# Folding the epsilons, the floor of the lengths and the gated biases of a four-layer stack into other operations

## The diff under test

- The epsilon is no longer added by an operation. The statistics of a tile get three more columns, which the aggregate reads as one more group; they hold constants set once. The power then reads the variance directly.
- The floor of the squared lengths was a maximum with a constant. Now the sums are written beside a constant, 16 pairs of two, and a maximum is taken over each pair.
- The biases of the gated product (`b1`) were operands of ScalarE and VectorE. Now six matmuls for each tile and inner layer put them into PSUM ahead of the product, from the rows of the other biases. GELU and the product are one operation each over 384 columns, where they were three over 128.
- The first two biases were split into three bf16 parts by VectorE at the start. Now they stay in f32 on one row, and a matmul with a row of ones adds them. The small constants (`narrow`) are loaded first on the other queue.
- The orders of all engines, the PSUM banks and the filler table are new. The fillers are 199 before and 247 after, by the tables.

```diff
-BIASES = 1408
+BIASES = 2944          # "w10": 1408, "w11": 2176
@@ order of TensorE
-        0.112223103103201.2103.2113..03223031011222330301102231312021031310230203210120320101321230213002303
...
+        .1020332302121013112.1312.220..310300312120333200121231312021031301203201320102320101321230230103203
...
@@ order of VectorE
-        .22230032111.130.0213023110130022..11.3322.111...130320221..2.03303023.13.10102221333200031122033112
...
+        312..1312000012332203102110233.11..121211.22..3030...230.30320.31011.2221333200031122031312200133110
...
-        FIRST = ("w_src", "ctx_t0", "xin0", "w_first", "ctx_t1", "ctx_t2")
-        BESIDE = ("mask_all", "mask_f", "narrow", "first_bias", "xin1", "mask_i", "bias")
+        FIRST = ("narrow", "w_src", "ctx_t0", "xin0", "w_first", "ctx_t1", "ctx_t2")
+        BESIDE = ("mask_all", "first_bias", "mask_f", "xin1", "mask_i", "bias")
@@ GpSimd, inv_std
-                    tile(f"{n}_eps")
+                    tile(f"{n}_var")
...
-                    tt(rstd[:, s:s + 1], rstd[:, s:s + 1], minus_half[:, 0:1], ALU.pow).then_inc(*done(f"{n}_rstd"))
+                    tt(rstd[:, s:s + 1], mv[:, s, 1:2], minus_half[:, 0:1], ALU.pow).then_inc(*done(f"{n}_rstd"))
@@ ScalarE
-                    for c in range(FFC):
-                        n_op = a.activation(wide_b[:, s, c * P:c * P + P], ps(f"{n}_hid", BANK + c * P, P), ACT.Gelu,
-                                            bias=b_1[:, L, 1, c:c + 1])
-                    n_op.then_inc(*done(f"{n}_bent"))
+                    a.activation(wide_b[:, s, 0:FFC * P], ps(f"{n}_hid", BANK, FFC * P), ACT.Gelu
+                                 ).then_inc(*done(f"{n}_bent"))
@@ VectorE
+            v.memset(den_and_least[:, :, :, 1], 1e-24)
+            v.memset(stats[:, :, 12:14], 0.0)
+            v.memset(stats[:, :, 14:15], D * LN_EPS)
+            v.memset(stats_sum[:, :, 6:8], 0.0)
+            v.memset(stats_sum[:, :, 8:9], D * LN_EPS * LN_EPS / (1.0 + LN_EPS))
...
-                split = rows[0:3, 0:2 * D]
-                for k in range(2):
-                    v.tensor_copy(split, first_bias[:])
-                    v.drain()
-                    stt(first_bias[:], split, less[0:3, k:k + 1], first_bias[:], ALU.mult, ALU.add)
-                    v.drain()
-                v.tensor_copy(split, first_bias[:])
-                ready("split")
...
-                    v.bn_aggr(mv[:, s, :], stats[:, s, 0, :]).then_inc(*done(f"{n}_var"))
-
-                def above_zero(n, eps=LN_EPS):
-
-                    yield f"{n}_eps"
-                    tile(f"{n}_var")
-                    ts(rstd[:, s:s + 1], mv[:, s, 1:2], eps, None, ALU.add).then_inc(*done(f"{n}_eps"))
+                    v.bn_aggr(mv[:, s, :], sums).then_inc(*done(f"{n}_var"))
...
-                    v.tensor_reduce(den[:, s, :], wide_c[:, s, 0:2 * BANK].rearrange("p (g e) -> p g e", g=16),
+                    v.tensor_reduce(den_and_least[:, s, :, 0], wide_c[:, s, 0:2 * BANK].rearrange("p (g e) -> p g e", g=16),
                                     AX.X, ALU.add).then_inc(*done(f"{n}_den"))
                     yield f"{n}_floor"
                     tile(f"{n}_den")
-                    ts(den[:, s, :], den[:, s, :], 1e-24, None, ALU.max).then_inc(*done(f"{n}_floor"))
+                    v.tensor_reduce(den[:, s, :], den_and_least[:, s], AX.X, ALU.max).then_inc(*done(f"{n}_floor"))
...
-                    for c in range(FFC):
-                        part = slice(c * P, c * P + P)
-                        m = stt(wide_a[:, s, part], ps(f"{n}_hid", c * P, P), b_1[:, L, 0, c:c + 1],
-                                wide_b[:, s, part], ALU.add, ALU.mult)
-                    m.then_inc(*done(f"{n}_gated"))
+                    tt(wide_a[:, s, 0:FFC * P], ps(f"{n}_hid", 0, FFC * P), wide_b[:, s, 0:FFC * P], ALU.mult
+                       ).then_inc(*done(f"{n}_gated"))
@@ TensorE, the gated product
                     take(f"{n}_hid")
...
+                    for half in (1, 0):
+                        for c in range(FFC):
+                            mm(ps(f"{n}_hid", half * BANK + c * P, P), bias_rows(f"w1{L}", P, (half * FFC + c) * P),
+                               row_sel[:], start=(c == 0), stop=False)
...
                     tile(f"{n}_lts")
...
                             m = mm(ps(f"{n}_hid", half * BANK + c * P, P), w_1[:, L, half, c, :], ht[:, s, :],
-                                   start=True, stop=True)
+                                   start=False, stop=(c == FFC - 1))
@@ TensorE, keys and values of layer 0
-                mm(ps("l0a_kv", 0, D), row_sel[:], bias_rows("v"), start=False, stop=True).then_inc(*done("l0a_kv"))
+                mm(ps("l0a_kv", 0, D), ones[0:1, :], first_bias[0:1, 0:D], start=False, stop=True).then_inc(*done("l0a_kv"))
```

More of the change, by code:

```diff
@@ L49 @@
 BIAS_AT = {"v": 0, "out": 128, "ff0": 256, "ff1": 384, "in": 512, "proj": 640, "conv": 768,
-           "logit": 1280}
-BIASES = 1408
-NARROW = ("b_q", "b_k", "mask_col", "gate_in", "ln_g", "ln_b", "b_1", "g_res", "part16", "part8", "own",
+           "logit": 1280, "w10": 1408, "w11": 2176}
+BIASES = 2944
+NARROW = ("b_q", "b_k", "mask_col", "gate_in", "ln_g", "ln_b", "g_res", "part16", "part8", "own",
           "patch_row", "position", "less")
-WIDTH = {"b_q": 1, "b_k": 1, "mask_col": TILES, "gate_in": 8, "ln_g": 2, "ln_b": 2, "b_1": 4 * FFC, "g_res": 1, "part16": 4,
+WIDTH = {"b_q": 1, "b_k": 1, "mask_col": TILES, "gate_in": 8, "ln_g": 2, "ln_b": 2, "g_res": 1, "part16": 4,
          "part8": 4, "own": 2, "patch_row": 1, "position": HELD, "less": 2}
@@ L77 @@
     "dve": """
[L78 to L86, removed]
+        l0a_st l0a_var l0a_y l0a_k l0a_qs l0a_max l0a_sub l0a_inv l0a_o l0a_x l0f_st l0f_var l0f_y l0f0_den
+        l0f0_floor l0f0_turned l0f0_kn l0f0_max l0f0_sub l0f0_inv l0f0_o l0f0_y1 l0f0_st l0f0_var l0f0_y
+        l0f0_gated l0f0_x l0f1_den l0f1_floor l0f1_turned l0f1_kn l0f1_max l0f1_sub l0f1_inv l0f1_o l0f1_y1
+        l0f1_st l0f1_var l0f1_y l0f1_gated l0f1_x l1a_st l1a_var l1a_y l1a_x l1f_st l1f_var l1f_lgs l1f_top
+        l1f_mid l1f_rest l1f_sel l1f_w l1f_o l1f_x l2a_st l2a_var l2a_y l2a_max l2a_sub l2a_inv l2a_o l2a_x
+        l2f_st l2f_var l2f_y l2f_abs l2f_lim l2f_inv l2f_step l2f_pre l2g_abs l2g_lim l2g_inv l2g_step l2g_x
+        l3a_st l3a_var l3a_y l3a_part l3a0_max l3a0_sub l3a1_max l3a1_sub l3a_inv l3a_o l3a_x l3f_st l3f_var
+        l3f_y l3f_abs l3f_lim l3f_inv l3f_step l3f_q l3f_act l3g_abs l3g_lim l3g_inv l3g_step l3f_x
         """.split(),
@@ L111 @@
     "prep": """
-        split masked biases lens_f search count plug centred steps turn0 turn1 ends clipped0 clipped1 clipped2 clipped3
+        masked biases lens_f search count plug centred steps turn0 turn1 ends clipped0 clipped1 clipped2 clipped3
         """.split(),
@@ L129 @@
     "pe": """
-        0.112223103103201.2103.2113..03223031011222330301102231312021031310230203210120320101321230213002303
-        3211021031231021031032031023203021320132001120231201233112302031122030312120330113301021233010121102
-        031301103210213020231020123023023230203123132323310201323
+        .1020332302121013112.1312.220..310300312120333200121231312021031301203201320102320101321230230103203
+        3112020131230120130132030232103012023102310212013201233121323001122030132120330113301021233010121103
@@ L133 @@
+        201301102130213020231020123023023230203123132323301021323
         """,
     "act": """
-        ..011220331C21020..A..133230112112321302.233031C.002B013122031300230D11202103.123B211100322200AD3301
-        3321012302103302301021323012.01213021203132103212030113130102120330230121132010031111031202230300201
-        2223023233003213102321303213120323
+        1.200332110B212..3.1A..2C3D0103121230113222.03330102013122031.300230112.02130123D201110C32A202030133
+        320112302B013302301012230312012012312301.32103212030113130102120330230121132013011011012302230300210
@@ L138 @@
+        2223023230013233102321033213201323
         """,
     "dve": """
-        .22230032111.130.0213023110130022..11.3322.111...130320221..2.03303023.13.10102221333200031122033112
-        2001331110012.22220003010333312201031123221000233301132200113322100111331000020322233323010001020111
-        2212232010101012223233031210213101212102023023031311122212030302303131303220333301131212111121130320
-        2010201020201200101333233133303231310100123120232302003010112103132320323032001213222320301330001001
@@ L144 @@
-        000020211111112223222232022003333303333311211222213333301023
+        312..1312000012332203102110233.11..121211.22..3030...230.30320.31011.2221333200031122031312200133110
+        012.320220033103122013011322210002333011322001133220011133000120333222010003021112212230101120232301
+        3012023212101210120203331112232133032030131032203303111311212121213030102020100020111021333233303233
```

(178 more changed lines are left out.)

21 lines of the change are left out of this document (removed).

## The program it belongs to

```python
def _layernorm(x, axis=-1, eps=1e-05):
    m = jnp.mean(x, axis=axis, keepdims=True)
    v = jnp.var(x, axis=axis, keepdims=True)
    return (x - m) / jnp.sqrt(v + eps)

def l2norm(t):
    return t / jnp.clip(jnp.linalg.norm(t, axis=-1, keepdims=True), 1e-12)

def _layer(x, wqkv, qs, ksc, wo, lg, lb, w1, b1, w2, b2):
    h = shift_token(x)
    qkv = h @ wqkv
    q, k, v = jnp.split(qkv, 3, axis=-1)
    ...
    q = l2norm(q) * qs
    k = l2norm(k) * ksc
    q, k = rotary_xpos(q, k)
    o = local_attention(q, k, v)
    ...
    x = x + o @ wo
    h = shift_token(x)
    mu = h.mean(-1, keepdims=True)
    var = h.var(-1, keepdims=True)
    h = (h - mu) / jnp.sqrt(var + 1e-05) * lg + lb
    h = h @ w1 + b1                 # 128 -> 2 x 341
    a, g = jnp.split(h, 2, axis=-1)
    h = a * jax.nn.gelu(g, approximate=False)
    x = x + h @ w2 + b2
    return x
```

## The kernel as it stood

| | |
|---|---|
| time, median of 2 runs | 240.91 us (239.96 to 241.85) |
| profiled execution, its own time | 242.79 us |
| its span on the slowest core | 241.1 us (cores: 231.0 to 241.1) |
| TensorE busy | 203.3 us, 84% |
| VectorE busy | 184.4 us, 76% |
| ScalarE busy | 129.1 us, 54% |
| GpSimd busy | 87.2 us, 36% |
| chain that ended last | TensorE 53%, VectorE 30%, issue 7%, ScalarE 6%, DMA 2% |
| floor of the lengths (L1235) in that chain | 2.7% |
| transfer of the first biases in that chain | 2% |
| GELU of the gated half, 24 pieces (L913, ScalarE) | 7.1 us busy, 366 ns each |

### Its profile

How to read it: one execution, slowest core, us unless ns; L and a number is a source line. 1 busy time by engine, 2 the same in 40 slices (tenths; PEclk the granted TensorE clock), 3 DMA queues, 4 the chain that set the end, 5 groups by cost and what they waited for, 6 DMA issues and landing times.

```text
span 241.1 us, 5749 instructions; the slowest of 8 cores (231.0 to 241.1 us)
## 1 busy us (share of the span) xinstructions
PE 203.3 (84%) x2159; PEld 144.2 (60%) x2159; DVE 184.4 (76%) x564; ACT 129.1 (54%) x278; POOL 87.2 (36%) x161
## 2 busy tenths in 40 slices
PE   8499639898858998989769999787777899899994
PEld 6276427754426888854548898655455657565343
DVE  1565423799998677499977787999988897984873
ACT  2033134445555655786547364337676787685274
POOL 2169300555777502649787021431132310011200
PEclk9859955999967999999999999999977999999999
DMA  5508992000065000000210002500047400000001
GB/s 103 153 5 232 300 351 71 0 3 0 1 149 160 5 3 0 0 3 0 57 33 4 3 1 75 196 0 1 3 87 171 94 0 4 3 3 0 0 3 44
DMA packets 18602, 13.99 MB, mean 58 GB/s; under 512 B 12228, under 2 KB 16011, under 8 KB 18447
## 3 DMA queue, kind: packets, MB, share of 16 engines
q1 hardware_dynamic: 17871, 13.40, 20.3%
q10 hardware_dynamic: 704, 0.24, 0.6%
HBM read 12.18 MB, written 0.27 MB: 52 GB/s over the span
## 4 chain that ended last, share of the span: by engine, by line
PE 53%; DVE 30%; issue 7%; ACT 6%; DMA 2%; ACTq 1%; DVEq 0%
PE ps_all L1515 7%; PE ps_all L1495 5%; PE ps_all L1852 5%; PE ps_all L1659 4%; DVE den L1231 4%; DVE wide_b L1245 3%; PE ps_all L1641 3%; PE ps_all L1564 3%; DVE mx L1177 3%; DVE den L1235 3%; PE ps_all L1507 2%; DMA first_bias<-in_bias 2%; PE ps_all L1803 2%; PE ps_all L1605 2%; PE ps_all L1668 2%
## 5 line engine op out<-in xcount | busy, mean ns | idle before, releaser
L612 POOL TENSOR_TENSOR rstd<-rstd,minus_half 128x1 f32<-128x1 f32 x40 | 22.3, 559 | 71.7 <-DVE rstd L1155 71.3
L1495 PE MATMUL ps_all<-still 128*128 128x256 bf16 x199 | 35.4, 308 | 3.8 <-POOL still L615 1.1
L1495 PEld LDWEIGHTS ps_all<-still 128*128 128x128 bf16 x199 | 21.1, 110 | 17.3 <-issue 5.0
L1177 DVE TENSOR_REDUCE mx<-ps_all 128x8 f32<-128x512 f32 (+1 forms) x24 | 20.7, 865 | 9.3 <-PE ps_all L1552 4.6
L612 POOL TENSOR_TENSOR wide_a<-wide_a,wide_b 128x512 f32<-128x512 f32 x16 | 22.3, 1410 | 8.2 <-DVE wide_b L1245 8.2
L859 ACT COPY wide_a<-ps_all 128x512 f32<-128x512 f32 (+1 forms) x24 | 17.0, 728 | 13.7 <-PE ps_all L1515 9.1
L1515 PE MATMUL ps_all<-ident,wide_b 128*128 128x128 f32 x128 | 19.6, 288 | 0.9 <-ACT wide_b L875 0.5
L875 ACT ACTIVATE wide_b<-wide_b 128x512 f32<-128x512 f32 (+1 forms) x20 | 14.3, 716 | 6.7 <-DVE wide_b L1180 6.6
L859 ACT COPY wide_c<-ps_all 128x128 f32<-128x128 f32 (+2 forms) x24 | 11.7, 496 | 11.3 <-PE ps_all L1515 7.3
L1591 PE MATMUL ps_all<-w_qkv,qt 128*128 128x512 f32 x32 | 15.4, 604 | 2.5 <-ACT qt L883 1.9
L1515 PEld LDWEIGHTS ps_all<-ident,wide_b 128*128 128x128 f32 x128 | 14.8, 147 | 2.6 <-DVE wide_b L1192 0.6
(11 more groups left out here) (247 smaller groups left out, 518.0 us busy)
## 6 DMA issues: line engine op xcount, KB each, us to landing
w_qkv<-in_w_qkv SPq DMA_DIRECT2D x2, 768.0 KB, 10.4
w<-in_w SPq DMA_DIRECT2D x3, 384.0 KB, 9.6
raw<-in_tern SPq DMA_DIRECT2D x1, 1024.0 KB, 14.1
wide_c<-wide_c SPq DMA_DIRECT2D x16, 64.0 KB, 2.1
wide_a<-in_k SPq DMA_DIRECT2D x4, 256.0 KB, 2.6
wide_a<-in_k SPq DMA_DIRECT2D x8, 128.0 KB, 3.3
v_pad<-in_v SPq DMA_DIRECT2D x8, 128.0 KB, 3.4
conv_rep<-in_conv_w SPq DMA_DIRECT2D x1, 768.0 KB, 4.4
```

What stands on the lines that cost most here:

```text
L612: return gp.tensor_tensor(o, a, b, op)
L1177: v.tensor_reduce(most, of, AX.X, ALU.max).then_inc(*done(f"{n}_max"))
L1495: mm(ps_all[:, bank, 0:STILL], still[:, 0:P], still[:], start=True, stop=True)
```

## Expected

VectorE was taken to bound layer 0's two query and key preparation stages, TensorE most of the chain elsewhere. 5.0 + 2.9 + 1.5 + 1.5 - 3.5 = 7.4 us off 240.9 gave 233.5 us, range 227 to 240.

## Timing with the edit

Slower: a run takes 0.6% more time than it did.

| | before | changed |
|---|---|---|
| time, median | 241.50 us (42 runs) | 243.50 us (43 runs) |
| ratio to before | | 1.006, 95% interval 1.0038 to 1.0082 |
| profiled execution, its own time | 242.79 us | 241.26 us |
| its span on the slowest core | 241.1 us | 239.4 us |
| TensorE / VectorE busy in that span | 203.3 / 184.4 us | 210.6 / 172.0 us |

A forecast was written before the change was run, and what follows sets the result against it.

The forecast's parts named there:

- The floor of the lengths: VectorE, layer 0 query and key preparation: eight long maxima at an estimated 0.2 us each give back 5.0 us.
- the epsilons: VectorE: 40 epsilon operations, 5.8 us, go; perhaps half on the path, counted as 2.9 us saved.
- the gated product and GELU: Gated product from 24 x 343 ns to 8 of about 0.55 us, GELU shorter too: 1.5 us saved.
- the split at the start: Split of the first biases leaves the start, where the chain passes through its transfer: about 1.5 us saved.
- cost on TensorE: 48 bias matmuls (10.6 us busy) and more fillers (8.5 us), mostly hidden: 3.5 us charged together.
- The four terms: Savings of 2.9 us on epsilons, 1.5 us on gated product and GELU, 1.5 us on the split; 3.5 us TensorE cost.
- the 48 more of them: Fillers rise from 199 to 247, 8.5 us meant for gaps; charged within 3.5 us shared with the bias matmuls.
- strongest way to the other side: Outside the two full VectorE stages TensorE, 84% busy, is the limit: about 245 us; no chance of its own given.
- The rival that I named: TensorE as true limit, bias matmuls and fillers half on the path: about 245 us; no chance of its own given.
- Its first half: With TensorE the limit outside the two full VectorE stages, only the floor's 5.0 us come through.
- Its second half: On TensorE, bias matmuls and fillers, 19 us, land on the path by half.

## Review

### Why the prediction was wrong

The forecast was 233.5 us, 3% faster, from operations taken off VectorE. The kernel got 0.6% slower: 243.5 against 241.5 us.

**The main cause is one turn of ScalarE.** The change also reordered the turns (the fixed order of stages of each engine), and the new order puts the tanh of the gates between two exponentials of layer 0's attention. They need different table sets, so two loads of 1.28 us stand on the path at 33.4 and 35.5 us, TensorE waits 2.3 us for the exponential, and afterwards its clock is at half on six of eight cores from 42 to 54 us, while it works off layer 0's output products and the first query and key products. With that one turn moved to the front, the changed kernel took 0.985 of the time before (interval 0.979 to 0.991) instead of 1.006. With every turn left alone and only the table set of the exponentials chosen so that it also holds tanh, it took 236.7 us against 241.1 (medians). With the new operations in the turns, banks and fillers of before, moving the tanh late took the ratio from 0.984 to 1.017. Both directions show it: the late tanh costs 2 to 3%, 5 to 8 us. Old and new turns are otherwise alike with the new operations: 0.984 and 0.985.

That is more than the 2.6 us of the loads. In the profiled executions the exponential behind the tanh starts 4.0 us after the copy ahead of it with the tanh late, and 1.1 us with it early. From that exponential to the first squares of the inner layers it then takes 20.5 to 21.5 us on the six cores with a clock of 0.50 from 42 to 54 us, and 16.0 and 16.5 us on the two with 0.72; with the tanh early it takes 13.7 us on the three cores with 1.00 and 19.4 us on the one with 0.50. So on a core that keeps its clock with the tanh early and loses it with the tanh late, the wait costs 2.9 us and the clock some 7 us. The granted clock, a mean over all cores and the whole span of the runs compared, was 0.954 in the changed kernel and 0.984 with the tanh early. The missing share is time at the lower level, twice over, so with the mean spans of the slowest cores it is 2 x 0.046 x 240.8 = 22 us a core against 2 x 0.016 x 235.2 = 7.5 us. Work of TensorE takes twice as long at the lower level, so by this estimate 14.5 us less of it are worth up to about 7 us where TensorE sets the pace. As the slowest core decides, and one core still loses its clock with the tanh early, the kernel's time falls by less than wait and clock together; how those 5 to 8 us divide was not separated.

The Trainium skill, "ScalarE: Activation LUTs", section "Table sets: the hidden batching unit", says to batch calls by set and that an exponential and a tanh from one set need one load. The run with the shared set bears this out. Its section "What ACT_TABLE_LOAD costs" gives about 1283 ns for the load and 1380 ns more for a drain. The load is as measured here (1283 ns); on this trace the tanh follows its load within 0.02 us and the load follows the copy before it within 0.02 us, so no drain of that size shows, and the time here goes by the measured 1.28 us.

**The floor of the lengths was right, in mechanism and size.** I read the 829 ns of a 128 x 16 maximum as a wait for GpSimd and forecast 5.0 us from a reduction over pairs in its place. With that edit alone in the old kernel, the operation took 184 ns, even inside a GpSimd sum, and the kernel took 0.979 of the time before (interval 0.972 to 0.986): 2.1% of 241 is 5.1 us, with 3 to 7 us inside the interval. By the Trainium skill, "SBUF — State Buffer", section "SBUF: two separate sides", VectorE, in some of its operations, and GpSimd take a pair of ports as an exclusive lock for a whole instruction. The traces agree in what they show: the long maximum started 1.2 us before the end of the GpSimd sum and ended with it (five of eight did so, at 1.22 us), and the reduction did not wait. That the ports are what it waited for was not tried.

**The other operations were overvalued.** I counted 2.9 us for the epsilons, 1.5 us for the gated product and GELU, 1.5 us for the split at the start and 3.5 us of cost on TensorE, 2.4 us in all. All operations in the old turns took 0.984, the floor alone 0.979, so together they gave nothing that can be measured. That is the second part of the miss: of the 3.7% between the forecast (0.969) and 1.006, the late tanh is 2.1% and these terms are the other 1.6%. The work did leave: VectorE's busy time fell from 184.4 to 172.0 us. The four terms were not tried one by one, but the traces tell on two. The 1.5 us at the start did not come: the first exponential of layer 0 starts at 22.5 to 25.5 us over the cores before, and at 23.8 to 26.4 us with all new operations in the old turns. The chain before passed through the transfer of the first biases (5.66 us, from 2.48 us on); with the split gone it passes through the transfer of x (5.75 us, from 2.23 us on). And the f32 matmuls that replaced the split biases take 2.9 us in the chain of that start (0.60, 0.72, 0.41, 0.41 and 0.72 us), where the bf16 ones took 0.7 us. The cost was over-priced as busy time too: I put 10.6 us for the 48 bias matmuls and 8.5 us for the fillers, and they came to 4.0 and 3.5 us.

**The fillers were not the cost that I charged.** I counted the 48 more of them as a cost. Taking the changed kernel's filler table back to the old one, with other places as well as fewer fillers, made it 2.3% slower (1.029 against 1.006 of before), with the first stage of the inner layers starting at 63.0 instead of 57.4 us.

**The step that failed is one that the forecast did not have.** It priced every operation by its row and took the new turns for neutral: neither its sum nor its strongest way to the other side has a term for them. The change itself shows the tanh moved: ScalarE's order began `..0112` before and begins `1.200332110B212..` after, where the second dot is the tanh; it stood ahead of all exponentials and stands behind three of them. With the old operations the new order, with its banks and fillers, cost 3.3%. The rival that I named (TensorE as the limit, with bias matmuls and fillers on the path, 245 us) came near the time by luck. Its first half, that only the floor's 5.0 us come through, is what the old turns with all new operations show (0.984, 0.979 with the floor alone). Its second half, that bias matmuls and fillers then take some 10 us on the path, is ruled out by the same run, which has the 48 bias matmuls, and by the changed kernel with the tanh early, which has the fillers too (0.985).

### To carry to other kernels

Where a change reorders an engine's work, read the order of ScalarE's functions first: count the table loads, and ask of each new one which engine waits behind it. A load on the path costs its own time and can cost the clock of a TensorE that runs dry behind it; one tanh moved by some positions cost 2 to 3%, and 40 operations of 0.15 us removed gave nothing that showed. Fold small operations away where the engine is full and the row shows a wait inside the operation itself (829 ns on average for 16 columns, 1.22 us in the long ones, against 148 ns for a like one); elsewhere busy time that leaves is not time that leaves.

### What the runs showed of the hardware

- With the tanh late, seven of eight cores have a wait of 2.3 us on TensorE that ends between 34 and 38 us. Six of them then have a clock of 0.50 (1.2 GHz) from 42 to 54 us, although TensorE is busy 11 of those 12 us; the seventh has 0.72. With the wait gone only one core of eight had 0.50, so the wait is not needed for it. The same program puts it on some cores and not on others, and the slowest core is then one that has it (236.5 us, where five others need 226 to 229).
- A VectorE maximum with a constant over 128 x 16 elements lasted 1.22 to 1.23 us in the five cases that began within the second half of a GpSimd sum, and 0.16 to 0.18 us in the three others. A VectorE reduction over 128 x 32 elements at the same place took 0.19 us.
- A f32 bias matmul from one row, two records in the trace, took 0.41 us at 2.4 GHz and 0.72 us at 1.2 GHz in the chain of the changed operations, where the old one of bf16 rows took 0.06 to 0.23 us. Eight of them stand in the start; what that costs was not tried alone.
